# Sine products of a chunk in one instruction, and the normalised outputs ahead of them

### Which function is being tuned?

```python
def attn_layer(x, Wqkv, qs, ksc, Wo):
    qkv = x @ Wqkv
    q, k, v = jnp.split(qkv, 3, -1)
    q, k, v = (sh(q), sh(k), sh(v))              # 16 heads of 64
    q = l2norm(q) * qs
    k = l2norm(k) * ksc
    q = q * cos * scale + rotate_half(q) * sin * scale
    k = k * cos * inv + rotate_half(k) * sin * inv   # rotate_half: (-x2, x1)
    out = local_attention(q, k, v)               # window 32, softmax
    return out @ Wo
for i in range(DEPTH):                           # DEPTH = 6
    x = attn_layer(shift_tokens(x), ...) + x
    x = ffn_layer(shift_tokens(x), ...) + x
```

### What was edited?

The two sine products of a chunk (128 x 256 each) become one of 128 x 512 that reads the halves of each head in reverse, with a negative step. `project` is split: the cosine product stays where it was, ahead of the normalising of a pair; the sine product and the sum of squares come after it, at the end of the step, and so does the splitting of the next layer's weights (`split_qkv`). The projection ahead of the first batch calls both parts in a row, as before. The diff in full:

```diff
--- before.py
+++ after.py
@@ -448,7 +448,7 @@
                                                 start=False, stop=False, skip_group_check=True)
                     last.then_inc(a.y.sem, 1)
 
-        def att_dve(dve, a, it, where, masks, scale, floor, before, beside, sink, spans, mine):
+        def att_dve(dve, a, it, where, masks, scale, floor, before, beside, behind, sink, spans, mine):
             steps, there = where
             for i in steps:
                 before(i)
@@ -494,6 +494,7 @@
                     dve.wait_ge(a.ot.sem, a.ot.after(it, p - 1))
                     nc.vector.tensor_tensor(o_n[:, p % 2, :].rearrange("p (c d) -> p c d", d=HD), o[:, :, 0:HD],
                                             inv.broadcast_to([P, 4, HD]), ALU.mult).then_inc(a.o.sem, 1)
+                behind(i)
 
         def exponentials(act, a, it, h, there, spans):
             if there(h):
@@ -1120,7 +1121,7 @@
                                 normed_a(b - 1)
 
                     att_dve(dve, A, it, span(A, kind == "first", kind == "last"), (mask_w[:, 0:P], mask_w[:, P:384]),
-                            lambda t, h: -0.125, lambda h: sink_g[:, h:h + 1], side, nothing, True, A_SPANS, even)
+                            lambda t, h: -0.125, lambda h: sink_g[:, h:h + 1], side, nothing, nothing, True, A_SPANS, even)
 
                 all_groups(dve, first, last, body)
 
@@ -1159,8 +1160,11 @@
                                         xt_hi2[HD:P, par, 1:S + 1].bitcast(F32), ALU.subtract).then_inc(lxt_lo.sem, 1)
 
             def project(z, n, it):
-                if n not in QK:
-                    return
+                if n in QK:
+                    rotate_a(z, n, it)
+                    rotate_b(z, n, it)
+
+            def rotate_a(z, n, it):
                 hs, c, t = it * 2 + z, n, n % 2
                 kind, ps = c // 2, qk_raw[:, t, :]
                 dve.wait_ge(lp_act.sem, lp_act.after(hs, n + 1))
@@ -1168,11 +1172,13 @@
                 nc.vector.tensor_tensor(
                     r_a[:, t, :].rearrange("p (h d) -> p h d", d=HD), ps.rearrange("p (h d) -> p h d", d=HD),
                     cos_s[:, kind, t, :].unsqueeze(1).broadcast_to([P, HC, HD]), ALU.mult)
-                for y in range(2):
-                    last = nc.vector.tensor_tensor(
-                        halves(r_b[:, t, :])[:, :, y, :], halves(ps)[:, :, 1 - y, :],
-                        sin_s[:, kind, t, y * 32:y * 32 + 32].unsqueeze(1).broadcast_to([P, HC, 32]), ALU.mult)
-                last.then_inc(lp_dve.sem, 1)
+
+            def rotate_b(z, n, it):
+                hs, c, t = it * 2 + z, n, n % 2
+                kind, ps = c // 2, qk_raw[:, t, :]
+                nc.vector.tensor_tensor(
+                    halves(r_b[:, t, :]), halves(ps)[:, :, ::-1, :],
+                    halves(sin_s[:, kind, t, :]).broadcast_to([P, HC, 2, HD // 2]), ALU.mult).then_inc(lp_dve.sem, 1)
                 dve.wait_ge(lp_sq.sem, lp_sq.after(hs, n + 1))
                 nc.vector.tensor_reduce(ssum[:, t, :], sq[:, t, :].rearrange("p (h d) -> p h d", d=HD),
                                         AX.X, ALU.add).then_inc(lp_sum.sem, 1)
@@ -1245,16 +1251,23 @@
                         for z, ahead, n, _ in events(i, not last):
                             if place == "end" and e == 1 and ahead and z == 0 and n == 0:
                                 dve.wait_ge(tab.sem, tab.after(l + 1, 4))
-                            if n is not None:
-                                project(z, n, it + ahead)
+                            if n in QK:
+                                rotate_a(z, n, it + ahead)
                         if place != "last" and i == X_AT:
                             shift_x(it + 2, e)
+
+                    def behind(i):
+
+                        s = i + e * LH
+                        for z, ahead, n, _ in events(i, not last):
+                            if n in QK:
+                                rotate_b(z, n, it + ahead)
                         if place == "end" and s in W_LO_AT:
                             split_qkv(l + 1, W_LO_AT.index(s))
 
                     att_dve(dve, B, it, span(B, first, last), (mask_l[:, 0:P], mask_l[:, P:288]),
                             lambda t, h: q_neg[:, t, h:h + 1],
-                            lambda h: 3.0e38, nothing, side, False, B_SPANS,
+                            lambda h: 3.0e38, nothing, side, behind, False, B_SPANS,
                             lambda i: fi is not None and i + e * LH in F_RELIEF)
 
             shift_x(0, 0)
```

### What did one profiled run look like?

How to read it: one execution, slowest core, us unless ns; L and a number is a source line. 1 busy time by engine, 2 the same in 40 slices (tenths; PEclk the granted TensorE clock), 3 DMA queues, 4 the chain that set the end, 5 groups by cost and what they waited for, 6 DMA issues and landing times.

```text
span 3681.3 us, 93609 instructions
## 1 busy us (share of the span) xinstructions
PE 3410.3 (93%) x23496; PEld 2893.4 (79%) x23496; DVE 2503.1 (68%) x9367; ACT 2714.9 (74%) x6677; POOL 1763.3 (48%) x2082
## 2 busy tenths in 40 slices
PE   7999999999998799998999999999999999999996
PEld 5888888888887588877778877787787777877885
DVE  4666666666665677776777777776777767777775
ACT  5666666666676587777787777887777877778874
POOL 1000000000000676666766767666667667677662
PEclk9999999999999799999999999999999999999998
DMA  3010010000001000000000000000000000000000
GB/s 105 36 41 37 38 38 37 36 38 37 36 38 55 19 4 4 8 10 23 4 4 8 28 8 4 8 28 8 4 1 11 25 8 4 8 28 7 5 4 15
DMA packets 62376, 78.96 MB, mean 21 GB/s; under 512 B 30070, under 2 KB 41972, under 8 KB 60916
## 3 DMA queue, kind: packets, MB, share of 16 engines
q1 hardware_dynamic: 61940, 74.13, 5.9%
HBM read 24.85 MB, written 1.05 MB: 7 GB/s over the span
## 4 chain that ended last, share of the span: by engine, by line
PE 64%; DVE 12%; issue 11%; ACT 10%; ACTq 1%; POOL 1%; DMA 1%; DVEq 0%; SPq 0%; POOLq 0%
PE bank L1429 9%; PE bank L1402 9%; PE bank L1503 8%; PE bank L447 6%; PE bank L1486 6%; PE bank L1409 5%; PE bank L1313 4%; PE bank L1315 4%; PE bank L1314 4%; DVE turns L1172 3%; PE bank L1494 3%; PE bank L439 3%; ACT qk_raw L935 3%; DVE ssum L1177 2%; PE bank L1478 2%
## 5 line engine op out<-in xcount | busy, mean ns | idle before, releaser
L505 ACT ACTIVATE p_e<-s_m,row_min 128x128 f32<-128x128 f32 (+2 forms) x2560 | 953.8, 425 | 7.4 <-DVE row_min L463 2.9
L463 DVE CUSTOM_DVE_ANT_0 s_m<-bank,mask_l,q_neg 128x128 f32<-128x128 f32 (+1 forms) x1536 | 500.0, 362 | 390.2 <-PE bank L1486 359.6
L1503 PEld LDWEIGHTS bank<-v_both,p_t 128*128 128x128 f32 x4608 | 598.2, 192 | 211.4 <-issue 122.9
L521 ACT ACTIVATE p_t<-bank 128x256 f32<-128x256 f32 (+2 forms) x1024 | 463.5, 453 | 376.8 <-PE bank L1409 244.1
L1503 PE MATMUL bank<-v_both,p_t 128*128 128x65 f32 x4608 | 625.9, 272 | 119.1 <-DVE o_n L495 85.7
L771 POOL TENSOR_TENSOR rinv<-sfl,neg_half 128x8 f32<-128x8 f32 x384 | 676.0, 1760 | 0.0
L463 DVE CUSTOM_DVE_ANT_0 s_m<-bank,mask_w,sink_g 128x128 f32<-128x128 f32 (+1 forms) x1024 | 387.6, 415 | 398.4 <-PE bank L1402 397.2
L544 POOL TENSOR_TENSOR row_sink<-row_min,rows_b 128x4 f32<-128x4 f32 x256 | 51.3, 200 | 1075.4 <-DVE row_min L463 1075.4
L1486 PE MATMUL bank<-f_arena 128*128 128x256 f32 (+1 forms) x1536 | 512.6, 416 | 13.9 <-issue 13.4
L769 POOL TENSOR_TENSOR r_s<-turns 128x512 f32<-128x512 f32 x384 | 493.0, 1284 | 30.7
L1402 PE MATMUL bank<-turns 128*128 128x256 f32 (+1 forms) x1024 | 414.1, 486 | 0.2 <-issue 0.2
(11 more groups left out here) (153 smaller groups left out, 6948.1 us busy)
## 6 DMA issues: line engine op xcount, KB each, us to landing
w_stage<-wr_arena SPq DMA_DIRECT2D x40, 384.0 KB, 2.6
raw<-in_wqkv SPq DMA_DIRECT2D x7, 1536.0 KB, 6.1
w_stage<-wr_arena SPq DMA_DIRECT2D x40, 256.0 KB, 2.3
w_stage<-wg_arena SPq DMA_DIRECT2D x24, 384.0 KB, 2.6
w_stage<-wg_arena SPq DMA_DIRECT2D x24, 256.0 KB, 2.3
wo_l<-in_wo_l SPq DMA_DIRECT2D x12, 256.0 KB, 2.8
f_in<-x_cur SPq DMA_DIRECT2D x24, 128.0 KB
f_in<-x_cur SPq DMA_DIRECT2D x24, 127.0 KB
```

The costliest lines, as they stand in the source:

```text
L463: nc.vector.tensor_tensor_reduce(out=s_m[:, h % a.ring, e * w:(e + 1) * w], in0=bank[B_S[t]][:, e * w:(e + 1) * w], in1=mask, scale=scale( ...
L505: last = nc.scalar.activation(p_e[:, h % a.ring, o:o + w], s_m[:, h % a.ring, e * w:(e + 1) * w], ACT.Exp, bias=row_min[:, c:c + 1], scale ...
L521: nc.scalar.activation(p_t[:, t, 0:2 * (pad + w)].rearrange("p (e n) -> p e n", e=2)[:, :, 0:w], bank[B_T[t]][:, 0:2 * (pad + w)].rearrang ...
L1503: last = nc.tensor.matmul(o_ps(e, t), p_t[:, t, c:c + P], v_l[:, t - k, 2 * p + e, :], start=(k == 0), stop=(k == t))
```

### What were the times without the change?

| what | value |
|---|---|
| time, median of 3 runs | 3684.87 us (3680.76 to 3685.86) |
| the profiled execution: its own time, its span | 3683.15 us, 3681.3 us |
| busy, share of the span: PE, PEld | 3410.3 us (93%), 2893.4 us (79%) |
| DVE, ACT, POOL | 2503.1 us (68%), 2714.9 us (74%), 1763.3 us (48%) |
| chain that ended last: PE, DVE, issue, ACT, POOL | 64%, 12%, 11%, 10%, 1% |
| mean granted TensorE clock | 0.983 |

### Did it help?

New time over old: 0.9885, so faster.

The kernel with the change takes 3640.98 us (median of 4 runs, 3637.87 to 3643.04) against 3683.14 us before: a ratio of 0.9885, 95% interval 0.9869 to 0.9902, or 42 us less. The profiled execution has a span of 3640.2 us, at a mean granted clock of 0.985 against 0.983.

The account below looks back on a forecast made before the run. It took TensorE to pace the second stage, with VectorE busy enough to hold it up. Terms: -43 us for earlier o_n, -4 for the merged sine product, +10 for later sums, together -37 us, about 3648 us, range 3605 to 3682.

Parts of the forecast that it names:

- o_n comes 1.26 us earlier, worth 43 us: Second stage: with sines and sum of squares behind o_n, it leaves 1.26 us earlier, saving 43 us of TensorE's waits.
- A third turns into other waits.: Of 64 us of TensorE's waits for o_n, about a third become waits on ScalarE or scores; 43 us stay.
- The merged product saves 23 us of VectorE, 4 us of it on the path.: One sine product for two saves 0.06 us x 384 chunks, 23 us of VectorE time; 4 us counted as gain.
- the negative step costs nothing: Assumption that the merged sine product reads the reversed halves at no extra cost on VectorE.
- Later sums cost 10 us.: Sums reach GpSimd about 0.6 us later; TensorE's chunk turns wait, perhaps one in eleven of 192 exposed: about 10 us.
- The way to the slower side: Reversed halves read slower, or later sums reach TensorE through GpSimd in most chunks: about 3750 us; slower by over 0.2%: 0.09.

Follow-up runs that it names:

- the run meant to price it alone: Whole change plus a second 128 x 512 cosine product between o_n and the sine product in even steps: 3745.41 us, ratio 1.0167 to the kernel before.

### Why the total came near the forecast, and its parts did not

The forecast was 3648 us, 37 us less than before; 3641 us was measured, 42 us less. The sum came near by luck: the order was put at far too much and the merge at far too little, and the two misses nearly cancelled. In what follows the merge is the one sine product in place of two, and the order is the sine product and the sum of squares behind o_n, the normalised outputs.

**Main cause.** The merge alone gives the gain. With the one sine product alone, in its old place, the kernel took 3644.3 us, 40.7 us less than before. The two parts do not add up: the order alone gave 18.6 us, the merge on top of it 25 us, and the order on top of the merge at most 3 us. Two things make up the merge's gain. One instruction of 512 columns in place of two of 256 takes VectorE 0.07 us less, 27 us over 384 chunks. And VectorE collides less with GpSimd's addition of the two products (r_s, 1.27 us each): a cosine product, with both inputs in SBUF, that starts while r_s runs ends only 0.55 us after r_s (all 75 such products of the trace before), and the gap between two sines lets GpSimd in (in the trace before 45 second sines were stretched by an instruction of GpSimd that had started during the first, 18 of them by r_s, 29.4 us in all). Stretched products fell from 151 to 94, their excess from 87.5 to 49.1 us; VectorE's busy time fell by 64 us. With r_s narrowed from 512 to 8 columns the stretching was nearly gone (5 products in place of 151) and the merge was worth 19.3 us. The Trainium skill, in "Vector Engine (DVE) Microarchitecture Reference", section 5.2, gives about 75 ns a VectorE instruction after queue overlap, on top of the time for its columns. The trace comes near that, with 0.67 us for two sines and 0.60 to 0.61 us for one.

**"o_n comes 1.26 us earlier, worth 43 us": the step that failed.** o_n did come that much earlier (from the start of the cosine product to the reciprocal it was 1.87 us in the step read before, 0.61 us after), and with the whole change the waits went from 85.7 us to 10.8. But the order alone left 39.2 us of them and brought only 18.6 us, and on top of the merge it brought 3 us (3641.0 against 3644.3, within the intervals). The forecast took a wait of TensorE for the price of the thing waited for. The order alone put more products under r_s: the same instructions took VectorE 66 us more, with 165.3 us of excess in place of 87.5. On top of the merge it cost VectorE 38.5 us more, with 93.5 us of excess in place of 49.1. Without most collisions, with r_s narrowed, the order left VectorE's busy time as it was (2398.8 against 2402.0 us) and was worth 31.6 us. So it has a gain of its own, most of which does not show on top of the merge, where VectorE pays for it in stretched products; how much of the 31.6 us is owed to GpSimd's shorter chain was not separated. An extra product put ahead of o_n cost no more than one put behind it (3738 and 3745 us), but with the product behind o_n 42 us more went into stretching, so this pair does not price o_n's place.

**"A third turns into other waits."** More did. TensorE's idle time (span less busy) went from 271 to 255 us, 16 us less against 75 us of waits for o_n removed; the rest came back at the turns of a chunk, at ScalarE's p_t (29.7 to 38.6 us) and at qk_raw (3.8 to 14.6 us). The other 25 us of the span are a lower busy time of TensorE for the same matmuls (3410.3 to 3385.2). Of that the clock gives some 8 us by an estimate, (1 - 0.983) x 3681 less (1 - 0.985) x 3640; for the other 17 no cause was shown.

**"The merged product saves 23 us of VectorE, 4 us of it on the path."** The 23 us was well sized (27). The 4 us was missed as widely as the order's 43: the merge was worth 25 to 40.7 us. The forecast counted the shorter instruction alone and left out the stretching, which the trace of before showed (a mean of 762 ns for the cosine product, 691 ns its median). VectorE had 7% to 12% of the chain and was 68% busy, and this was read as slack. It isn't: where VectorE's busy time changed and the order did not, the kernel's time moved by half to two thirds of it: -64 us gave -41, -33 us gave -19 (r_s narrowed), +163 us gave +97 and +205 us gave +104 (an extra product ahead of o_n, and behind it). These are four comparisons within one kernel. That the negative step costs nothing held: 683 ns against the cosine's 691 (medians).

**"Later sums cost 10 us."** TensorE's turns wait 19 us more for GpSimd, and GpSimd's share of the chain rose from 1% to 9%. r_s itself took 26 us more in all (a mean of 1350 ns against 1284), most of it where a sine product started at the same moment and held it up. The direction was right, the size perhaps half of the true one; the run meant to price it alone also stretched products, so its time doesn't settle it.

**The way to the slower side** named reversed halves that read slower, or sums late enough to reach TensorE in most chunks. Neither came. The danger that the runs showed was not named: the order puts products under r_s, and with two sine products it brought 18.6 us where it brought 31.6 us with r_s narrowed.

What stays open: how much of the 57 us that the narrowed r_s gains belongs to the collisions and how much to GpSimd's shorter chain; what o_n's place is worth by itself; and whether merge and order add up without collisions, which was not run.

### What carries over to other kernels?

Before pricing a VectorE reorder, look at mean against median of its instructions with two SBUF inputs. A mean well above (762 against 691 ns here) is a sign that they collide with GpSimd's, which the timeline can confirm. Then the number of such instructions, and where they fall under GpSimd's wide ones, count as much as their length (38 us against 27 here). Price a wait by what the engine waited for does all the time: in this kernel 1 us less work on an engine 68% busy gave half to two thirds of a us, while taking another 37 us off TensorE's waits for it (47.9 to 10.8), by an order that made VectorE busier, gave at most 3 us on top.

### What did the runs show of the hardware?

- In the kernel before, a VectorE product of 128 x 512 with both inputs in SBUF that starts inside GpSimd's r_s ends 0.545 to 0.553 us after r_s, one of 128 x 256 0.277 to 0.287 us after it: they end as if they had begun only behind it. In the kernel after, the worst sine took 1.78 us in place of 0.68. Masks and o_n, with an operand in PSUM, were never stretched, nor were the sums of squares, which read one SBUF tensor, though 67 started inside an r_s before.
- It goes both ways: in the kernel after, 35 sine products started within 3 ns behind the start of an r_s, kept their 0.68 us, and it was r_s that took 1.8 us in place of 1.27. The mean of r_s grew from 1284 ns to 1350.
- It does not hold for every instruction of GpSimd that reads SBUF: 472 products of the kernel before started inside rinv, a power of 128 x 8 of 1.76 us, and none was stretched. Why is open.
- The scaling of f_xn (one SBUF tensor and two columns, 128 x 128) was stretched as well, 23 times of 96, each time inside an r_s, by 0.97 us on the mean (22.4 us in all).
- A negative step over halves of 32 elements ran at the rate of the plain product, 683 against 691 ns.
